# In the FFN steps of a fused transformer block, gate and up products go round three PSUM banks, and the fourth serves the row maxima as their third bank

## The chip, the cores and the metric

One Trainium2 chip, one core. The metric is the device time of one execution in microseconds (us); lower is better. Engines are named as in the profile: PE is TensorE, DVE is VectorE, ACT is ScalarE, POOL is GpSimd, SP issues the DMAs.

## The reference, cut to what matters

```python
x  = L0_attn_x                                    # (4, 1024, 256) fp32
xn = layernorm(x)
# branch 1: causal attention (16 heads of 16, 4 key/value heads, rope), then a mixture of 8 experts, top 2
s  = attn_and_moe(xn)
# branch 2: a gated FFN whose weights are -1, 0 or 1
g  = einsum('th,ih->ti', xn, gate_w) * gate_s     # 256 -> 704
u  = einsum('th,ih->ti', xn, up_w)  * up_s
f  = einsum('ti,hi->th', silu(g) * u, down_w) * down_s
out = x + s * silu(f)
```

In the attention, `softmax(logits * scale)` is over the causal keys of each query; the kernel takes each row's maximum off the logits before it takes the exponential.

## The kernel before

**One pass per batch entry.** A `body(b)` runs four times, once for each of the 4 batch entries (L = 1024 tokens, as 2 chunks of 512 columns, CHUNKS = 2). Every engine has its own instruction list in program order, and semaphores (`wait_ge`, `then_inc`) tie the lists together. A body has four stages: rope and the stacking of q and k, beside FFN steps 0 to 5; the row maxima of the first groups, beside FFN steps 6 to 11; scores, exponentials and values, beside the remaining row maxima; the experts, with what prepares the next body.

**FFN steps.** The loop over `j` in `range(CHUNKS * FM)` (12 steps, L1517 to L1549) has one step for each chunk and each block of 128 hidden units. PE makes the gate product (L1523, helper `three`, L1318: four 512-column matmuls, as the low halves of these weights are zero), then the up product (L1538, four matmuls), then `down(j - 1)` (L1494, four matmuls into `ps_acc`). ACT takes silu of the gate product into `sgf` (L882). DVE multiplies the up product into it (L1139, counted by `fh_done`). ACT rounds that to `hd_hi` (L891), POOL makes the rest `hd_lo` (L752, `flo_done`), and `down(j)` waits for `flo_done` (L1496). After the last step, `down(11)` (L1549) stands alone; the exponentials' table load and the scores come behind it.

**Row maxima.** To know each row's maximum, PE makes the logits once ahead of time in pieces of at most 512 columns ("max" steps, L1392, for the causal corner with a mask product, L1396), and DVE reduces each from PSUM: L1096 without, L1093 with an added mask. An "mrow" step turns the finished maxima (PE L1405, DVE copy L1109) once POOL has split them into three bf16 parts (L723 to L726, `mpart_done`). The pieces are numbered n = 0, 1, 2, ... in order (`spare[s]`; "turn" steps of the attention output are numbered along later). The first 36 run inside FFN steps 6 to 11, six to a step (`early[j]`). PE places them so: one behind the gate product, one in the middle of the up product, one behind it, one ahead of each half of `down(j - 1)`, one at the end. DVE does the first two of the six, then the multiply L1139, then the other four. n = 15 and n = 27 are the two mrow steps among the 36.

**Banks.** PSUM is `ps_spare` (2 banks), `ps_main` (4), `ps_acc` (2). In the FFN steps, gate products alternate between `ps_main` 0 and 1, up products between 2 and 3. Piece n goes into `ps_spare` bank n % 2, so PE may only issue it when DVE is done with piece n - 2 (`bank_free`, L1372; semaphore `max_used`). In the score stage, scores use all four banks of `ps_main` in two pairs (L1567).

Before its up product of step 0, PE waits until the last body's products with the FFN factor have been taken (`gmul_done`, L1532).

Of the kernel before, what the change touches and what calls it, by code (L numbers as in the profile page):

```python
# [7 lines left out]
P = 128  # L8
# [16 lines left out]
CH = 512  # L25
# [160 lines left out]
def build(nc, x, w_q, w_k, w_v, w_o, attn_w, moe_w, gate_w, w1, w3, w2,  # L186
# [15 lines left out]

    def bank_of(s):
        return 1 if s == last_turn else spare[s] % 2

    ctx = ExitStack()
    with ctx:
# [251 lines left out]
        def gate_bank(c, u):  # L459
            return ps_main[:, 2 + u, :] if c else ps_spare[:, 1, :]  # L460

        def qkv_bank(i):
# [319 lines left out]
        def _(act):  # L782
# [61 lines left out]
            def body(b):  # L844
# [24 lines left out]
                for j in range(CHUNKS * FM):  # L869
                    c, m = divmod(j, FM)  # L870
                    if 1 <= j <= TILES // 2:
                        part_hi(2 * j - 2)
                    if 2 * j + 2 < TILES:
                        take_qkv(b, 2 * j + 2)
                    if 1 <= j <= TILES // 2:
                        part_mid(2 * j - 2)
                    if c and m == 1:
                        ffn_tail(c - 1)
                    act.wait_ge(fg_ps.sem, fg_ps.at(b, j + 1))
                    if j >= 2:  # L880
                        act.wait_ge(flo_done.sem, flo_done.at(b, j - 1))
                    nc.scalar.activation(sgf[:, j % 2, :], ps_main[:, j % 2, :], ACT.Silu, scale=scale_g[:, m:m + 1])\  # L882
                        .then_inc(fsil_done.sem, 1)
                    if 1 <= j <= TILES // 2:
                        part_hi(2 * j - 1)
                    if 2 * j + 3 < TILES:
                        take_qkv(b, 2 * j + 3)
                    act.wait_ge(fh_done.sem, fh_done.at(b, j + 1))
                    if j >= 2:
                        act.wait_ge(fd_ps.sem, fd_ps.at(b, j - 1))  # L890
                    nc.scalar.activation(hd_hi[:, j % 2, :], sgf[:, j % 2, :], ACT.Copy).then_inc(fhi_done.sem, 1)  # L891
                    if 1 <= j <= TILES // 2:
                        part_mid(2 * j - 1)
# [65 lines left out]
        def _(dve):  # L959
# [71 lines left out]
            def body(b):  # L1031
# [50 lines left out]
                def spare_step(s):  # L1082
                    if s[0] == "max":
# [7 lines left out]
                        if masked_on_vector(units[c][u]):  # L1091
                            o = ps_spare[:, bank_of(s), 0:kn]
                            last = nc.vector.tensor_tensor_reduce(o, o, causal[:, CH - kn:CH], 1.0, LOWEST,  # L1093
                                                                  ALU.add, ALU.max, dst)
                        else:
                            last = nc.vector.reduce_max(  # L1096
                                dst, ps_spare[:, bank_of(s), 0:nj * kn].rearrange("p (j n) -> p j n", j=nj), AX_X)
                        last.then_inc(max_used.sem, 1)
# [4 lines left out]
                    elif s[0] == "mrow":  # L1103
# [3 lines left out]
                        if h >= 2:  # L1107
                            dve.wait_ge(mrow_in[h % 2].sem, mrow_in[h % 2].at(b, 16 * (h // 2)))
                        nc.vector.tensor_copy(mrow[:, g % 2, :],  # L1109
                                              ps_spare[0:GH * MROWS, bank_of(s), :].bitcast(BF16)[:, 0:CH])\  # L1110
                            .then_inc(max_used.sem, 1)
                    elif s[0] == "turn":
                        _, g, c = s
                        dve.wait_ge(max_ps.sem, max_ps.at(b, spare[s] + 1))
                        src = ps_spare[:, bank_of(s), :].rearrange("p (t j e) -> p t j e", t=CT, j=GH)
                        if (g, c) != (0, 0):

                            dve.wait_ge(max_used.sem, max_used.at(b, spare[("turn", *GROUPS[turn_of(g, c) - 1])] + 1))
                        link(nc.vector.reciprocal(rden[:, :, :], src[:, :, :, HD]))  # L1119
                        for t in range(CT):  # L1120
                            o = ao[:, c * CT + t, g * GH * HD:(g + 1) * GH * HD].rearrange("p (j e) -> p j e", j=GH)
                            last = nc.vector.tensor_tensor(
                                o, src[:, t, :, 0:HD],
                                rden[:, t, :].rearrange("p (j a) -> p j a", a=1).to_broadcast([P, GH, HD]), ALU.mult)
                        last.then_inc(max_used.sem, 1)

                for j in range(CHUNKS * FM):
# [6 lines left out]
                    for s in early[j][:2]:  # L1134
# [3 lines left out]
                    dve.wait_ge(fsil_done.sem, fsil_done.at(b, j + 1))  # L1138
                    nc.vector.scalar_tensor_tensor(out=sgf[:, j % 2, :], in0=ps_main[:, 2 + j % 2, :],  # L1139
                                                   scalar=scale_u[:, m:m + 1], in1=sgf[:, j % 2, :],  # L1140
# [170 lines left out]
        def _(pe):  # L1311
# [45 lines left out]
            def body(b, whole):  # L1357
# [14 lines left out]
                def bank_free(s):  # L1372

                    n = spare[s]
                    if n == 0:
                        pe.wait_ge(pr_done.sem, pr_done.at(b, TILES))
                    elif n >= 2:
                        pe.wait_ge(max_used.sem, max_used.at(b, n - 1))

                def spare_step(s):  # L1380
                    if s[0] == "max":
# [7 lines left out]
                        for n, j in enumerate(heads):  # L1389
                            o = ps_spare[:, bank_of(s), n * kn:(n + 1) * kn]  # L1390
                            diag = k0 + kn == (qt + 1) * P and not masked_on_vector(units[c][u])
# [7 lines left out]
                    elif s[0] == "mrow":  # L1399
                        _, g, c = s  # L1400
                        pe.wait_ge(mpart_done.sem, mpart_done.at(b, turn_of(g, c) + 1))
                        bank_free(s)
                        o = ps_spare[0:GH * MROWS, bank_of(s), :].bitcast(BF16)
                        for t in range(CT):
# [3 lines left out]
                    elif s[0] == "turn":  # L1408
# [4 lines left out]
                        for t in range(CT):  # L1413
                            ins = nc.tensor.transpose(ps_spare[:, bank_of(s), t * P:(t + 1) * P],  # L1414
                                                      ot[:, h % 2, t * P:(t + 1) * P], ident[:, :])
# [101 lines left out]
                for j in range(CHUNKS * FM):  # L1517
# [3 lines left out]
                    if j >= 2:  # L1521
                        pe.wait_ge(fsil_done.sem, fsil_done.at(b, j - 1))
                    three(ps_main[:, j % 2, :], fgate, xnT, w_of, x_of, range(KD),  # L1523
                          without="a" if whole else None).then_inc(fg_ps.sem, 1)
# [4 lines left out]
                    for s in early[j][:1]:  # L1529
                        spare_step(s)  # L1530
                    if j == 0:
                        pe.wait_ge(gmul_done.sem, gmul_done.at(b, 0))  # L1532
                    elif j >= 2:
                        pe.wait_ge(fh_done.sem, fh_done.at(b, j - 1))
                    for k in range(KD):
                        for s in early[j][1:2] if k else []:
                            spare_step(s)
                        ins = three(ps_main[:, 2 + j % 2, :], fup, xnT, w_of, x_of, [k], first=(k == 0),  # L1538
                                    last=(k == KD - 1), without="a" if whole else None)
# [11 lines left out]
                for s in [m for seg in segments(late) for m in micro_steps(seg)]:  # L1551
                    if s[0] == "score":
# [11 lines left out]
                        elif n == 0:  # L1564
                            pe.wait_ge(fh_done.sem, fh_done.at(b, CHUNKS * FM))
                        for j in range(2):
                            ins = nc.tensor.matmul(ps_main[:, 2 * pr + j, 0:w],  # L1567
# [132 lines left out]
```

## Time and profile before

| | us |
|---|---|
| median of 3 runs | 1133.51 (1132.45 to 1134.74) |
| the profiled execution's own time | 1132.98 |
| its span (first to last instruction) | 1131.3 |
| PE busy in the span | 1037.8 (92%) |
| DVE busy | 850.2 (75%) |
| ACT busy | 583.5 (52%) |
| POOL busy | 366.8 (32%) |

The span is what the trace covers; 1.7 us of the execution lie around it. Rows of a timeline begin with an instruction's start in us from the span's start and its length; a bracket at the end is the idle time of its engine before it and what ended that. PE's matmuls are pipelined, and their modelled lengths overlap: the pace of PE is read from the starts of successive rows, not from the lengths. The four bodies start some 272 us apart; the rows are of the second body unless their times say otherwise.

### The profile page before, as it was taken

The numbers are of one execution on the slowest core, as the hardware profiler recorded it, in microseconds if no ns is written. First come the engines' busy times: TensorE is split into PE (matmuls) and PEld (weight loads), VectorE is DVE, ScalarE is ACT, GpSimd is POOL, SyncE is SP. The second block draws the span as 40 slices with busy tenths as digits, with TensorE's granted clock in tenths as the row PEclk, the third lists the DMA queues.
The fourth block names the chain that finished last, engine by engine and source line by source line (L and its number), as shares of the span: only waits on it lengthen the run. The fifth ranks groups of instructions, "written<-read, shape, count | busy, mean of one in ns | idle before, by whom it ended". The sixth has DMA issues, their size and how long they took to land.

```text
span 1131.3 us, 18730 instructions
## 1 busy us (share of the span) xinstructions
PE 1037.8 (92%) x6530; PEld 626.4 (55%) x6530; DVE 850.2 (75%) x2176; ACT 583.5 (52%) x902; POOL 366.8 (32%) x691
## 2 busy tenths in 40 slices
PE   2788999999989999899998999999999999999997
PEld 2654343278865334348885434336887543433886
DVE  5778888467878888727887888845788788883687
ACT  5744565734363665673345465564435356557342
POOL 5343312234343321222543342213344333122342
PEclk9999999999999999999999999999999999999999
DMA  8290000000158000000128300000013900000002
GB/s 216 68 122 10 2 1 2 20 20 19 62 90 83 2 2 2 2 20 19 38 76 105 37 1 3 1 21 19 1 61 80 113 2 2 1 2 20 20 20 76
DMA packets 49777, 41.32 MB, mean 37 GB/s; under 512 B 9680, under 2 KB 49168, under 8 KB 49680
## 3 DMA queue, kind: packets, MB, share of 16 engines
q1 hardware_dynamic: 49680, 40.08, 19.5%
q8 instruction: 54, 0.88, 0.3%
q14 instruction: 43, 0.35, 0.1%
HBM read 19.74 MB, written 4.19 MB: 21 GB/s over the span
## 4 chain that ended last, share of the span: by engine, by line
PE 66%; DVE 18%; issue 7%; ACT 5%; POOL 3%; SPq 0%; DMA 0%; DVEq 0%; ACTq 0%; POOLq 0%
PE ps_main L1318 20%; PE ps_acc L1318 9%; PE ps_acc L1593 9%; PE ps_spare L1392 9%; PE ps_main L1567 6%; PE ps_spare L1318 6%; DVE mxa L1096 5%; DVE ps_spare L1093 4%; ACT pexp L933 3%; DVE sgf L1139 2%; PE ps_spare L1414 1%; PE ps_spare L1396 1%; POOL hd_lo L752 1%; PE ps_spare L1327 1%; DVE rb L1060 1%
## 5 line engine op out<-in xcount | busy, mean ns | idle before, releaser
L933 ACT ACTIVATE pexp<-ps_main 128x1024 f32<-128x1024 f32 (+3 forms) x384 | 293.2, 809 | 173.0 <-PE ps_main L1567 170.7
L1392 PE MATMUL ps_spare<-ks,qs 96*128 96x512 bf16 (+3 forms) x768 | 228.4, 331 | 31.5 <-DVE mxa L1096 11.7
L1096 DVE TENSOR_REDUCE mxa<-ps_spare 128x1 f32<-128x512 f32 (+2 forms) x304 | 199.7, 686 | 47.8 <-PE ps_spare L1392 27.3
L765 POOL TENSOR_SCALAR_AFFINE_SELECT pexp<-pexp 128x256 f32<-128x256 f32 x256 | 102.2, 407 | 355.8 <-ACT pexp L933 353.6
L1392 PEld LDWEIGHTS ps_spare<-ks,qs 96*128 96x128 bf16 x768 | 71.7, 97 | 218.7 <-DVE mxa L1096 79.8
L1567 PE MATMUL ps_main<-qs,ks 99*128 99x512 bf16 (+3 forms) x768 | 175.4, 327 | 5.0 <-ACT pexp L933 4.6
L1093 DVE CUSTOM_DVE_ANT_0 ps_spare<-ps_spare,causal 128x384 f32<-128x384 f32 (+1 forms) x256 | 157.4, 639 | 19.8 <-PE ps_spare L1392 17.0
L1593 PE MATMUL ps_acc<-pexp,vt 128*32 128x512 f32 (+3 forms) x1536 | 163.9, 498 | 2.6 <-POOL pexp L765 2.4
L773 POOL TENSOR_TENSOR gu_lo<-sgm,gu_hi 128x512 fp32r<-128x512 f32 x64 | 82.8, 1293 | 168.8 <-ACT gu_hi L952 124.7
L952 ACT ACTIVATE gu_hi<-sgm 128x512 fp32r<-128x512 f32 x64 | 40.5, 633 | 125.4 <-DVE sgm L1294 125.4
L1567 PEld LDWEIGHTS ps_main<-qs,ks 99*128 99x128 bf16 x768 | 65.6, 98 | 69.9 <-ACT pexp L933 33.7
L752 POOL TENSOR_TENSOR hd_lo<-sgf,hd_hi 128x512 fp32r<-128x512 f32 x48 | 61.5, 1282 | 112.5 <-ACT hd_hi L891 112.4
L1194 DVE SCALAR_TENSOR_TENSOR x<-ps_acc,shares,x 128x256 f32<-128x256 f32 x176 | 74.2, 477 | 4.0 <-PE ps_acc L1318 1.9
L1294 DVE TENSOR_TENSOR sgm<-ps_main,sgm 128x512 f32<-128x512 f32 x64 | 43.9, 686 | 26.1 <-PE ps_main L1318 20.1
L947 ACT ACTIVATE sgm<-ps_main 128x512 f32<-128x512 f32 x64 | 38.2, 597 | 47.2 <-PE ps_main L1318 47.1
L891 ACT ACTIVATE hd_hi<-sgf 128x512 fp32r<-128x512 f32 x48 | 30.3, 631 | 60.2 <-DVE sgf L1139 60.2
L1593 PEld LDWEIGHTS ps_acc<-pexp,vt 128*32 128x32 f32 x1536 | 30.5, 108 | 55.8 <-issue 35.8
L1318 PE MATMUL ps_main<-hmT_hi,wg_hi 128*128 128x512 f32 x128 | 53.4, 417 | 0.0
L1119 DVE RECIPROCAL rden<-ps_spare 128x16 f32<-128x16 f32 x32 | 8.2, 258 | 59.0 <-PE ps_spare L1414 59.0
L677 POOL TENSOR_TENSOR ra<-qk,cos_t 128x256 f32<-128x256 f32 x64 | 34.2, 560 | 56.1 <-DVE qk L1066 35.4
L1318 PE MATMUL ps_main<-hmT_hi,wu_hi 128*128 128x512 f32 x128 | 52.3, 409 | 0.0
L882 ACT ACTIVATE sgf<-ps_main,scale_g 128x512 f32<-128x512 f32 x48 | 32.8, 683 | 37.0 <-PE ps_main L1318 37.0
(217 smaller groups left out, 2219.8 us busy)
## 6 DMA issues: line engine op xcount, KB each, us to landing
xr<-in_L_attn_x_dram SPq DMA_DIRECT2D x100, 128.0 KB, 2.2
qs<-qkT SPq DMA_DIRECT2D x96, 128.0 KB, 7.6
out_dram<-x SPq DMA_DIRECT2D x16, 256.0 KB, 2.3
ks<-qkT SPq DMA_DIRECT2D x48, 64.0 KB, 6.0
stage_w<-in_L_attn_w_dram SPq DMA_DIRECT2D x4, 512.0 KB, 5.1
stage_w<-in_L_attn_w_dram SPq DMA_DIRECT2D x1, 1024.0 KB, 6.0
stage_w<-in_L_ffn_gate_w_dram SPq DMA_DIRECT2D x1, 704.0 KB, 6.9
stage_w<-in_L_ffn_up_w_dram SPq DMA_DIRECT2D x1, 704.0 KB, 8.5
```

What stands on the lines that cost most here:

```text
L752: nc.gpsimd.tensor_tensor(hd_lo[:, j % 2, :], sgf[:, j % 2, :], hd_hi[:, j % 2, :].bitcast(F32), ALU.subtract).then_inc(flo_done.sem, 1)
L765: nc.gpsimd.affine_select(out=v, in_=v, compare_op=ALU.is_ge, fill=0.0, base=0, pattern=[[0, 2], [1, P]], channel_multiplier=-1)\
L773: nc.gpsimd.tensor_tensor(gu_lo[:, n % 3, :], sgm[:, n % 2, :], gu_hi[:, n % 3, :].bitcast(F32), ALU.subtract).then_inc(mlo_done.sem, 1)
L933: nc.scalar.activation(pexp[:, n % 4, :, 0:w], ps_main[:, 2 * pr:2 * pr + 2, 0:w], ACT.Exp, scale=SCALE).then_inc(exp_done.sem, 1)
L1093: last = nc.vector.tensor_tensor_reduce(o, o, causal[:, CH - kn:CH], 1.0, LOWEST, ALU.add, ALU.max, dst)
L1096: last = nc.vector.reduce_max(dst, ps_spare[:, bank_of(s), 0:nj * kn].rearrange("p (j n) -> p j n", j=nj), AX_X)
L1194: last = nc.vector.scalar_tensor_tensor(out=x1[:, i, :], in0=down_bank(n, u)[:, t * D:(t + 1) * D], scalar=shares[:, c, 2 * u + t, e:e + 1 ...
L1294: nc.vector.tensor_tensor(sgm[:, s, :], ps_main[:, 2 + s, :], sgm[:, s, :], ALU.mult)\
L1318: ins = nc.tensor.matmul(out_ap, a_sel(a[x], k), b_sel(bb[y], k), start=first and n == 0, stop=last and n == len(todo) - 1, skip_group_che ...
L1392: ins = nc.tensor.matmul(o, qs[0:SROWS, c, g * GH + j, (qt - c * CT) * P:(qt - c * CT + 1) * P], ks[0:SROWS, g, k0:k0 + kn], start=True, s ...
L1567: ins = nc.tensor.matmul(ps_main[:, 2 * pr + j, 0:w], ks[0:SROWS + MROWS, g, kt * P:(kt + 1) * P], qs[0:SROWS + MROWS, c, g * GH + 2 * pr ...
L1593: ins = nc.tensor.matmul(ps_acc[j * VW:(j + 1) * VW, h % 2, q0:CH], vt[:, kt, g, :], pexp[:, (2 * n + j // 2) % 4, j % 2, 0:CH - q0], star ...
```

## The change

FFN products go round banks 0, 1 and 2 of `ps_main` (gate j in bank 2j % 3, up j in bank (2j + 1) % 3). Bank 3 of `ps_main` becomes a third bank for the first 36 pieces (n % 3 in place of n % 2); from n = 36 on, pieces use the two banks of `ps_spare` again. The waits follow: piece n < 36 waits for piece n - 3; the gate product of step j >= 2 waits for the DVE multiply of step j - 2 in place of the silu of step j - 2; the up product of step j >= 1 waits for the silu of step j - 1 in place of the multiply of step j - 2; the wait for `gmul_done` moves from the up product of step 0 to the gate product of step 1; and the second pair of the first score waits until the last piece in bank 3 has been reduced.

```diff
-    def bank_of(s):
-        return 1 if s == last_turn else spare[s] % 2
+    in_ffn = sum(len(e) for e in early)
+    bank, freed_by, user = {}, {}, {}
+    for s, n in spare.items():
+        bank[s] = 1 if s == last_turn else n % 3 if n < in_ffn else n % 2
+        freed_by[s] = user.get(bank[s])
+        user[bank[s]] = n
+    third_last = user[2]
...
+        def ffn_bank(j, up):
+            return ps_main[:, (2 * j + up) % 3, :]
+
+        def spare_bank(s):
+            return ps_spare[:, bank[s], :] if bank[s] < 2 else ps_main[:, 3, :]
...
                 def bank_free(s):
 
-                    n = spare[s]
-                    if n == 0:
+                    if spare[s] == 0:
                         pe.wait_ge(pr_done.sem, pr_done.at(b, TILES))
-                    elif n >= 2:
-                        pe.wait_ge(max_used.sem, max_used.at(b, n - 1))
+                    elif freed_by[s] is not None:
+                        pe.wait_ge(max_used.sem, max_used.at(b, freed_by[s] + 1))
...
                     if j >= 2:
-                        pe.wait_ge(fsil_done.sem, fsil_done.at(b, j - 1))
-                    three(ps_main[:, j % 2, :], fgate, xnT, w_of, x_of, range(KD),
+                        pe.wait_ge(fh_done.sem, fh_done.at(b, j - 1))
+                    elif j:
+                        pe.wait_ge(gmul_done.sem, gmul_done.at(b, 0))
+                    three(ffn_bank(j, 0), fgate, xnT, w_of, x_of, range(KD),
                           without="a" if whole else None).then_inc(fg_ps.sem, 1)
...
-                    if j == 0:
-                        pe.wait_ge(gmul_done.sem, gmul_done.at(b, 0))
-                    elif j >= 2:
-                        pe.wait_ge(fh_done.sem, fh_done.at(b, j - 1))
+                    if j:
+                        pe.wait_ge(fsil_done.sem, fsil_done.at(b, j))
                     for k in range(KD):
                         for s in early[j][1:2] if k else []:
                             spare_step(s)
-                        ins = three(ps_main[:, 2 + j % 2, :], fup, xnT, w_of, x_of, [k], first=(k == 0),
+                        ins = three(ffn_bank(j, 1), fup, xnT, w_of, x_of, [k], first=(k == 0),
                                     last=(k == KD - 1), without="a" if whole else None)
...
                             pe.wait_ge(fh_done.sem, fh_done.at(b, CHUNKS * FM))
+                        if n == 1:
+                            pe.wait_ge(max_used.sem, max_used.at(b, third_last + 1))
```

The silu (L882), the multiply (L1139), and PE's and DVE's piece steps (L1092, L1098, L1109, L1115, L1390, L1403, L1414) name the new banks through `ffn_bank` and `spare_bank`. No instruction that computes is added, removed or reordered.

## Rows read from the trace of the kernel before

**Rows 1.** Chain of work that ended last, its shares by engine

```profile
PE 66%; DVE 18%; issue 7%; ACT 5%; POOL 3%; SPq 0%; DMA 0%; DVEq 0%; ACTq 0%; POOLq 0%
```

**Rows 2.** Windows of steps 6, 7, 8, 11: length, engines' busy us, clock, DMA share

```profile
338.90:344.08 5.18, 4.80 (x32) 2.90 (x31) 3.37 (x8) 1.95 (x3) 1.84 (x2) 1.00 1.18 122
344.08:349.49 5.41, 4.82 (x27) 2.85 (x27) 4.82 (x15) 2.48 (x4) 1.83 (x2) 1.00 1.19 113
349.49:354.54 5.05, 4.82 (x31) 2.84 (x29) 3.93 (x10) 1.32 (x2) 1.68 (x6) 1.00 1.18 114
...
365.00:370.57 5.57, 4.99 (x27) 2.87 (x26) 4.91 (x15) 1.32 (x2) 2.06 (x3) 1.00 0.01 2
```

**Rows 3.** PE timeline, step 6: pieces n = 4 and 5

```profile
343.43 0.34 PE L1392 MATMUL ps_spare<-ks,qs 96*128 96x384 bf16 x1 [0.38 <-DVE mxa L1096]
...
344.08 0.34 PE L1392 MATMUL ps_spare<-ks,qs 96*128 96x384 bf16 x1
```

**Rows 4.** PE timeline, step 7: pieces 7, 8, 9, 10, a down matmul, piece 11

```profile
345.85 0.39 PE L1392 MATMUL ps_spare<-ks,qs 96*128 96x512 bf16 x1
...
346.54 0.39 PE L1392 MATMUL ps_spare<-ks,qs 96*128 96x512 bf16 x1
347.18 0.38 PE L1392 MATMUL ps_spare<-ks,qs 96*128 96x512 bf16 x1 [0.26 <-DVE mxa L1093]
...
348.36 0.39 PE L1392 MATMUL ps_spare<-ks,qs 96*128 96x512 bf16 x1 [0.33 <-DVE mxa L1093]
...
348.82 0.40 PE L1318 MATMUL ps_acc<-hd_lo,fdown_hi 128*128 128x512 f32 x1
349.06 0.23 PE L1392 MATMUL ps_spare<-ks,qs 96*128 96x128 bf16 x1
```

**Rows 5.** DVE timeline, step 7: piece 7, the multiply, piece 8

```profile
346.28 0.70 DVE L1093 CUSTOM_DVE_ANT_0 ps_spare<-ps_spare,causal 128x512 f32<-128x512 f32 x1
...
346.89 0.74 DVE L1139 SCALAR_TENSOR_TENSOR sgf<-ps_main,scale_u,sgf 128x512 f32<-128x512 f32 x1
347.56 0.69 DVE L1093 CUSTOM_DVE_ANT_0 ps_spare<-ps_spare,causal 128x512 f32<-128x512 f32 x1
```

**Rows 6.** PE timeline, step 8: pieces 14, 15, a down matmul, pieces 16, 17

```profile
352.27 0.34 PE L1392 MATMUL ps_spare<-ks,qs 96*128 96x384 bf16 x1
352.78 0.38 PE L1405 MATMUL ps_spare<-identb,mpart 128*12 128x128 bf16 x4 [0.18 <-DVE mxa L1096]
...
353.44 0.40 PE L1318 MATMUL ps_acc<-hd_lo,fdown_hi 128*128 128x512 f32 x1
353.88 0.34 PE L1392 MATMUL ps_spare<-ks,qs 96*128 96x384 bf16 x1
...
354.52 0.34 PE L1392 MATMUL ps_spare<-ks,qs 96*128 96x384 bf16 x1
```

**Rows 7.** DVE timeline, step 8: piece 13

```profile
351.94 0.69 DVE L1096 TENSOR_REDUCE mxa<-ps_spare 128x2 f32<-128x512 f32 x1 [0.18 <-PE ps_spare L1396]
```

**Rows 8.** Step 11: PE piece 31

```profile
366.75 0.39 PE L1392 MATMUL ps_spare<-ks,qs 96*128 96x512 bf16 x1
```

**Rows 9.** Step 11: DVE multiply

```profile
367.79 0.75 DVE L1139 SCALAR_TENSOR_TENSOR sgf<-ps_main,scale_u,sgf 128x512 f32<-128x512 f32 x1
```

**Rows 10.** After step 11: the weight load of down(11), its engine's wait

```profile
370.61 0.19 PEld L1318 LDWEIGHTS ps_acc<-hd_hi,fdown_hi 128*128 128x128 f32 x1 [0.20 <-POOL hd_lo L752]
```

**Rows 11.** ACT timeline: the silu of step 4

```profile
334.31 0.67 ACT L882 ACTIVATE sgf<-ps_main,scale_g 128x512 f32<-128x512 f32 x1
```

**Rows 12.** PE timeline: the up product of step 5

```profile
336.21 0.39 PE L1318 MATMUL ps_main<-xnT_hi,fup_hi 128*128 128x512 f32 x1
```

**Rows 13.** POOL timeline: the last part of the first maxima

```profile
350.64 0.27 POOL L726 TENSOR_TENSOR mpart<-mres,mpart 128x16 bf16<-128x16 f32 x1
```

**Rows 14.** Window at the start of step 5 of the last body, columns as in Rows 2

```profile
879.00:881.00 2.00, 2.00 (x7) 1.62 (x6) 1.39 (x3) 1.49 (x3) 0.00 (x0) 0.50 1.18 113
```

**Rows 15.** PE timeline, step 4 of the last body: after a wait

```profile
876.74 0.52 PE L1366 MATMUL ps_spare<-ident,qk 128*128 128x128 f32 x3 [1.69 <-DVE rr L1073]
```

More of the change, by code:

```diff
@@ L881, in body @@
                         act.wait_ge(flo_done.sem, flo_done.at(b, j - 1))
-                    nc.scalar.activation(sgf[:, j % 2, :], ps_main[:, j % 2, :], ACT.Silu, scale=scale_g[:, m:m + 1])\
+                    nc.scalar.activation(sgf[:, j % 2, :], ffn_bank(j, 0), ACT.Silu, scale=scale_g[:, m:m + 1])\
                         .then_inc(fsil_done.sem, 1)
@@ L1091, in spare_step @@
                         if masked_on_vector(units[c][u]):
-                            o = ps_spare[:, bank_of(s), 0:kn]
+                            o = spare_bank(s)[:, 0:kn]
                             last = nc.vector.tensor_tensor_reduce(o, o, causal[:, CH - kn:CH], 1.0, LOWEST,
@@ L1096, in spare_step @@
                             last = nc.vector.reduce_max(
-                                dst, ps_spare[:, bank_of(s), 0:nj * kn].rearrange("p (j n) -> p j n", j=nj), AX_X)
+                                dst, spare_bank(s)[:, 0:nj * kn].rearrange("p (j n) -> p j n", j=nj), AX_X)
                         last.then_inc(max_used.sem, 1)
@@ L1109, in spare_step @@
                         nc.vector.tensor_copy(mrow[:, g % 2, :],
-                                              ps_spare[0:GH * MROWS, bank_of(s), :].bitcast(BF16)[:, 0:CH])\
+                                              spare_bank(s)[0:GH * MROWS, :].bitcast(BF16)[:, 0:CH])\
                             .then_inc(max_used.sem, 1)
@@ L1114, in spare_step @@
                         dve.wait_ge(max_ps.sem, max_ps.at(b, spare[s] + 1))
-                        src = ps_spare[:, bank_of(s), :].rearrange("p (t j e) -> p t j e", t=CT, j=GH)
+                        src = spare_bank(s)[:, :].rearrange("p (t j e) -> p t j e", t=CT, j=GH)
                         if (g, c) != (0, 0):
@@ L1138, in body @@
                     dve.wait_ge(fsil_done.sem, fsil_done.at(b, j + 1))
-                    nc.vector.scalar_tensor_tensor(out=sgf[:, j % 2, :], in0=ps_main[:, 2 + j % 2, :],
+                    nc.vector.scalar_tensor_tensor(out=sgf[:, j % 2, :], in0=ffn_bank(j, 1),
                                                    scalar=scale_u[:, m:m + 1], in1=sgf[:, j % 2, :],
@@ L1389, in spare_step @@
                         for n, j in enumerate(heads):
-                            o = ps_spare[:, bank_of(s), n * kn:(n + 1) * kn]
+                            o = spare_bank(s)[:, n * kn:(n + 1) * kn]
                             diag = k0 + kn == (qt + 1) * P and not masked_on_vector(units[c][u])
@@ L1402, in spare_step @@
                         bank_free(s)
-                        o = ps_spare[0:GH * MROWS, bank_of(s), :].bitcast(BF16)
+                        o = spare_bank(s)[0:GH * MROWS, :].bitcast(BF16)
                         for t in range(CT):
@@ L1413, in spare_step @@
                         for t in range(CT):
-                            ins = nc.tensor.transpose(ps_spare[:, bank_of(s), t * P:(t + 1) * P],
+                            ins = nc.tensor.transpose(spare_bank(s)[:, t * P:(t + 1) * P],
                                                       ot[:, h % 2, t * P:(t + 1) * P], ident[:, :])
```

## The prediction

> **What bounds the kernel now.** I read the chain of waits first. PE holds 66% of the chain and DVE 18% [rows 1], so time is won where PE stands still for DVE. Then I read the windows of FFN steps 6 to 11, the only ones with row maxima in them. Steps 7 and 8 take 5.41 and 5.05 us, while PE is busy for 4.82 in each [rows 2]; PE stands still there for 0.2 to 0.5 us at a time, at the same places in every body. Last I read both timelines of such a step, to see what ends each wait. Before pieces n = 4, 9, 10 and 15 PE is released by a DVE reduction [rows 3, 4, 6], which is the two-bank rule: piece n needs piece n - 2 out. DVE is no steady bound. It is busy for 4.82 of 5.41 us in step 7 but 3.93 of 5.05 in step 8 [rows 2], and before piece 13 it waits for PE itself [rows 7]. Each engine waits for the other in turn, which a third bank can smooth.
>
> **Pace without waits, on PE.** Piece 10 to piece 11 is 0.70 us, and holds one 512-column piece and two down matmuls; a down matmul is 0.24 (348.82 to 349.06), so a 512-column piece is 0.22 [rows 4]. Piece 16 to 17 is 0.64 with the same two matmuls, so a 384-column piece is 0.16 [rows 6].
>
> **Step 6.** Pieces 3 and 4 wait; 5 does not. Piece 4 goes out at 343.43, when piece 2 is out, and piece 5 at 344.08 [rows 3]. With three banks it is piece 5 that needs piece 2, and DVE is not faster, so piece 5 goes out at 343.43. Gain 0.65.
>
> **Step 7.** Piece 9 comes 0.64 behind piece 8 where 0.22 would do: wait 0.42. Piece 10 comes 1.18 behind piece 9 where 0.70 would do: wait 0.48 [rows 4]. Both go, 0.90. What is late next is piece 11, which needs piece 8. PE would go from piece 7 to 11 in 0.69 + 0.22 + 0.70 + 0.70 = 2.31 us [rows 4]. DVE starts piece 7 0.43 behind its issue, the multiply 0.61 later, piece 8 another 0.67 later, and PE has that bank 0.80 after that (347.56 to 348.36) [rows 4, 5]: 2.51 us. New wait 0.20, gain 0.70.
>
> **Step 8.** Piece 15 comes 0.51 behind piece 14 where 0.16 would do: 0.35. Piece 16 comes 0.20 behind the end of a down matmul at 353.44 + 0.24 [rows 6]. Both go, 0.55. Late next would be piece 17, which needs piece 14. That one is released at 353.88, 1.61 behind its issue; PE arrives after 0.16 + 0.90 + 0.64 = 1.70 [rows 6]. No wait, but only 0.09 to spare. Gain 0.55. Piece 15 also needs POOL's parts: these are ready at 350.91 [rows 13], and piece 15 would come at 352.78 - 0.65 - 0.70 - 0.35 = 351.08, while POOL's work, which follows the multiply of step 7, comes some 0.65 earlier too. It stays hidden with some 0.8 us to spare.
>
> **Steps 9 and 10** repeat 7 and 8, instruction for instruction and in the length of their windows: 0.70 and 0.55.
>
> **Step 11 gives nothing.** Behind it stands down(11), which needs the multiply, ACT's rounding and POOL's rest. The multiply starts 1.04 behind piece 31 [rows 8, 9] (0.43 until DVE reads it, 0.61 for the piece, as in step 7), and down(11) 2.82 behind the multiply [rows 9, 10]. That 3.86 has no bank wait of pieces 32 to 35 in it. PE comes to down(11) 0.90 - 0.20 sooner and waits there 0.20 + 0.70 = 0.90 in place of today's 0.20 [rows 10]. So the step keeps its 5.57 us [rows 2].
>
> **The other parts.** The up product of step j waits for the silu one step back. The tightest case is step 5: that silu ends at 334.98 and the product begins at 336.21 [rows 11, 12], 1.23 to spare. Cost 0; if the cover went, PE would pay what lies beyond. The gate product's wait for the multiply two steps back is already implied by `down(j - 2)`, which PE has passed. The wait for `gmul_done` moves to a later place and can only cost less. The wait ahead of the first score's second pair is for piece 35; by then PE has itself waited for piece 38, for the sake of piece 40: 0. Reads and writes of another `ps_main` bank: DVE's multiply reads `ps_main` today in 0.74 to 0.75 us and reductions read `ps_spare` in 0.69 [rows 5, 7, 9]. I take 0, and bound it by 0.05 either way for each piece in bank 3. Behind down(11) everything hangs on it (table load, exponentials, pieces 36 on, which have two banks as before); the q and k transfers are over by then (DMA share 0.01 in step 11 against 1.18 in step 8 [rows 2]). So the gain is carried whole.
>
> **Sum.** 0.65 + 0.70 + 0.55 + 0.70 + 0.55 = 3.15 us a body, 12.6 us for four. The profiled execution took 1132.98 us (span 1131.3), which gives 1120.4; the median of the runs is 0.5 above it, so on the median 1120.9.
>
> **Unknowns.** The new waits before pieces 11 and 23 could vanish (0.40 a body more: 3.55, or 1119.3) or grow. Pieces 17 and 29 have 0.09 to spare; 0.05 more for each piece on DVE, over the three or four pieces between, would cost up to 0.2 at each of the four places, so 2.35 a body, or 1124.1. The granted clock matters too. In the last body it is 0.50, the level of 1.2 GHz, for a window of 2.0 us [rows 14], after PE had idled 1.69 us [rows 15]; in the windows of rows 2 it is 1.00. That window costs up to half its length, 1.0 us. An earlier start of each body may move such a fall away (1.0 less) or bring one more (1.0 more).
>
> **Rivals.**
> - *DVE is late by one more piece (9 in 100).* In each of steps 6 to 10 half of the wait comes back at the next piece. For it: 4.82 of 5.41 us busy in step 7. Against: 3.93 of 5.05 in step 8 [rows 2] and the idle time in rows 7. It gives 6.3 us: 1127.2.
> - *More banks, no gain (4 in 100).* DVE's own rate sets the stage, and PE's waits only move from the bank to down(j - 1) or on. That needs DVE without gaps; rows 7 show one. It gives 1133.5. The Trainium skill, "TensorE: Matmul & The Clock Gate", section on how clock oscillation bites in real kernels, tells of a kernel in which double-buffering PSUM brought nothing further; by that rule the sum would be 0.
> - *Slower by the clock (3 in 100).* Place: the wait ahead of down(11), now 0.9 us, beside short waits before it. If TensorE fell to its lower level there and stayed through steps 6 to 11, its busy time of 4.80 to 4.99 a step [rows 2] would take about twice as long: some 29 us a body more, less the 5 or so of waits that would then be covered, so about 24, or 1133.5 + 96 = 1230. It decides against the change from 3.15 us a body lost, that is from some 6 us at the lower level in each body. For it: rows 14 and 15, a fall behind an idle time of 1.69. Against: the waits of 0.2 to 0.5 us of today [rows 4, 6] with 1.00 granted in each window of rows 2, and the change makes PE's work denser, not thinner. The same page of the Trainium skill has a section on a second failure of the clock, in which cycling matmuls through PSUM banks left small idle times and the clock went up and down; by that rule this time would be the one to expect. Here the trace disagrees so far, with its 1.00.
> - *It does not do what it says.* Would need another wait to stand behind the bank's. The only candidates are silu (1.23 to spare) and POOL's parts (0.8), both above; it is part of the case without gain.
>
> **How the numbers follow.** The main case has 84 in 100, at 1120.9. By itself it runs from 1117.8 (3.55 a body, a little more from faster hand-overs, one clock fall less) to 1125.2 (2.35 a body and one clock fall more), and holds some 80 within it. The cases left out are the three rivals with 16, and the main case's own tails with 4. A difference of 0.2%, 2.3 us, is about what a measurement of this kernel can tell from no change. Faster by more than that: the main case and the first rival, 93. Within it: 4. Slower: 3.
>
> **What would show it.** In the trace after: the stretch from the start of step 6 to down(11) at 28.5 us in place of 31.67 (338.90 to 370.57 [rows 2]); no idle time on PE before pieces 9, 10, 15, 16; some 0.2 before 11 and 23; 0.9 before down(11) with POOL as its releaser; windows of steps 7 to 10 all near 4.7 and 4.5 us; body to body 3.15 us shorter. Wrong would be: idle time before pieces 17 and 29, before an up product with ACT as releaser, or before piece 15 with POOL; a score stage longer than before; or a clock under 1.00 in these steps.

## The result, and the profile after

The kernel after takes 1122.16 us (median of 4 runs, 1120.41 to 1122.43), the kernel before 1133.24 beside it (4 runs, 1132.45 to 1134.74): a ratio of 0.9898 with a 95% interval of 0.9887 to 0.991, so 11.1 us less. The profiled execution of after took 1120.41 us, its span is 1118.7. In the traces each body is 2.90 us shorter between the start of step 6 and down(11), where the forecast had 3.15.

The chain by engine, of the kernel after:

```profile
PE 66%; DVE 15%; issue 8%; ACT 5%; POOL 4%; SPq 0%; DMA 0%; DVEq 0%; POOLq 0%; ACTq 0%
```

DVE's share falls from 18% to 15% [rows 1]; no other share moves by more than a point.

The windows of steps 6 to 11 of the second body, each from the first matmul of its gate product to that of the next, the last one to down(11); columns as in rows 2:

```profile
336.01:340.54 4.53, 4.53 (x32) 2.97 (x31) 2.73 (x5) 1.95 (x3) 1.28 (x1) 1.00 1.18 125
340.54:345.21 4.67, 4.63 (x27) 2.82 (x27) 4.60 (x14) 2.48 (x4) 1.72 (x2) 1.00 1.19 112
345.21:349.83 4.62, 4.62 (x31) 2.82 (x29) 4.21 (x12) 1.32 (x2) 1.94 (x6) 1.00 1.18 116
349.83:354.59 4.76, 4.63 (x27) 2.83 (x27) 4.25 (x14) 1.32 (x2) 1.71 (x2) 1.00 1.17 122
354.59:359.20 4.61, 4.61 (x32) 2.82 (x29) 4.13 (x12) 1.32 (x2) 1.87 (x6) 1.00 0.38 41
359.20:364.78 5.58, 4.84 (x28) 2.84 (x27) 5.07 (x16) 1.32 (x2) 2.51 (x3) 1.00 0.01 2
```

PE now fills steps 6, 8 and 10 by these windows, and stands still in 7 and 9 and at the end of 11. Within step 6 a wait of 0.04 is left before piece 5, which comes 0.69 behind piece 4 where 0.65 would do [rows 3]. DVE's busy time in these six windows falls little, from 25.76 to 24.98 us, while their length falls from 31.67 to 28.77. Against 5.18, 5.41 and 5.05 for steps 6, 7 and 8 [rows 2] that is 0.65, 0.74 and 0.43 less. Step 11 is as long as before, and PE's clock is granted in full throughout.

The PE timeline of step 7: pieces 8, 9 and 10, a down matmul, and the first matmul of piece 11.

```profile
342.95 0.39 PE L1402 MATMUL ps_main<-ks,qs 96*128 96x512 bf16 x1
343.18 0.38 PE L1402 MATMUL ps_spare<-ks,qs 96*128 96x512 bf16 x1
...
343.87 0.39 PE L1402 MATMUL ps_spare<-ks,qs 96*128 96x512 bf16 x1
...
344.33 0.40 PE L1329 MATMUL ps_acc<-hd_lo,fdown_hi 128*128 128x512 f32 x1
344.76 0.23 PE L1402 MATMUL ps_main<-ks,qs 96*128 96x128 bf16 x1
```

Piece 9 follows piece 8 in 0.23 us and piece 10 follows it in 0.69, where it had been 0.64 and 1.18 [rows 4]. Both waits are gone. A new one stands before piece 11: the down matmul is through at 344.33 + 0.24 = 344.57, piece 11 comes at 344.76, so 0.19. No bracket marks it, since the modelled lengths of the matmuls overlap; it shows in the starts. The DVE timeline has the path to it: piece 7, the multiply, piece 8.

```profile
342.68 0.70 DVE L1104 CUSTOM_DVE_ANT_0 ps_spare<-ps_spare,causal 128x512 f32<-128x512 f32 x1
...
343.29 0.75 DVE L1150 SCALAR_TENSOR_TENSOR sgf<-ps_main,scale_u,sgf 128x512 f32<-128x512 f32 x1
343.96 0.69 DVE L1104 CUSTOM_DVE_ANT_0 ps_main<-ps_main,causal 128x512 f32<-128x512 f32 x1
```

Piece 7 is on PE at 342.25, on DVE 0.43 later, the multiply 0.61 later, piece 8 0.67 later, and piece 11 may go 0.80 after that: the 2.51 of the forecast, link by link.

The PE timeline of step 8: pieces 14 and 15, a down matmul, pieces 16 and 17.

```profile
347.98 0.34 PE L1402 MATMUL ps_main<-ks,qs 96*128 96x384 bf16 x1
348.25 0.39 PE L1415 MATMUL ps_spare<-identb,mpart 128*12 128x128 bf16 x4
...
348.91 0.40 PE L1329 MATMUL ps_acc<-hd_lo,fdown_hi 128*128 128x512 f32 x1
349.14 0.34 PE L1402 MATMUL ps_spare<-ks,qs 96*128 96x384 bf16 x1
...
349.79 0.34 PE L1402 MATMUL ps_main<-ks,qs 96*128 96x384 bf16 x1
```

Piece 15, the mrow step, comes 0.27 behind piece 14, where 0.51 [rows 6] had been and 0.16 was forecast. Piece 16 stands right behind the down matmul, and piece 17 comes 0.65 later, without a wait. POOL's parts for piece 15 are ready at 347.04 + 0.27 = 347.31, 0.94 ahead of it.

The end of step 11, both timelines: the multiply on DVE, the rest on POOL, the last part of piece 35 and then down(11) on PE.

```profile
361.97 0.75 DVE L1150 SCALAR_TENSOR_TENSOR sgf<-ps_main,scale_u,sgf 128x512 f32<-128x512 f32 x1
...
363.46 1.26 POOL L763 TENSOR_TENSOR hd_lo<-sgf,hd_hi 128x512 fp32r<-128x512 f32 x1 [3.05 <-PE ps_acc L1329]
```

```profile
363.86 0.22 PE L1406 MATMUL ps_main<-causal,identb 128*128 128x128 bf16 x1
364.78 0.50 PE L1329 MATMUL ps_acc<-hd_hi,fdown_hi 128*128 128x512 f32 x1 [0.70 <-POOL hd_lo L763]
```

down(11) starts 2.81 behind the multiply, as before [rows 9, 10], and PE waits for it: 0.70 by the modelled end of piece 35, some 0.86 by PE's pace (0.06 for the last matmul).

### The profile page after: what moved, and what is told of

It reads as the page before. It is cut to its first block, busy times and chain, and to the rows that moved or that the text cites. A ratio compares the mean times of both kernels' runs of the same rounds, so it can differ in the third digit from the quotient of the medians.

```text
span 1118.7 us, 18730 instructions
## 1 busy us (share of the span) xinstructions
PE 1030.3 (92%) x6530; PEld 623.4 (56%) x6530; DVE 846.4 (76%) x2176; ACT 583.9 (52%) x902; POOL 368.0 (33%) x691
## 4 chain that ended last, share of the span: by engine, by line
PE 66%; DVE 15%; issue 8%; ACT 5%; POOL 4%; SPq 0%; DMA 0%; DVEq 0%; POOLq 0%; ACTq 0%
PE ps_main L1329 20%; PE ps_acc L1329 10%; PE ps_acc L1605 9%; PE ps_spare L1402 8%; PE ps_main L1579 6%; PE ps_spare L1329 6%; DVE mxa L1107 5%; ACT pexp L944 3%; DVE ps_spare L1104 3%; POOL hd_lo L763 2%; PE ps_spare L1424 2%; PE ps_spare L1406 1%; PE ps_spare L1338 1%; DVE rb L1071 1%; PE ps_main L1402 1%
## 5 line engine op out<-in xcount | busy, mean ns | idle before, releaser
L1402 PE MATMUL ps_spare<-ks,qs 96*128 96x512 bf16 (+3 forms) x680 | 208.3, 339 | 22.5 <-DVE mxa L1107 10.2
L1107 DVE TENSOR_REDUCE mxa<-ps_spare 128x1 f32<-128x512 f32 (+2 forms) x288 | 188.7, 686 | 44.1 <-PE ps_spare L1402 27.3
L1402 PEld LDWEIGHTS ps_spare<-ks,qs 96*128 96x128 bf16 x680 | 63.4, 97 | 188.9 <-DVE mxa L1107 72.8
L1104 DVE CUSTOM_DVE_ANT_0 ps_spare<-ps_spare,causal 128x384 f32<-128x384 f32 (+1 forms) x224 | 138.7, 643 | 15.7 <-PE ps_spare L1402 13.3
L1329 PE MATMUL ps_acc<-hd_hi,fdown_hi 128*128 128x512 f32 x96 | 47.0, 489 | 5.2 <-POOL hd_lo L763 5.2
```

The costliest lines, as they stand in the source:

```text
L1107: last = nc.vector.reduce_max(dst, spare_bank(s)[:, 0:nj * kn].rearrange("p (j n) -> p j n", j=nj), AX_X)
L1329: ins = nc.tensor.matmul(out_ap, a_sel(a[x], k), b_sel(bb[y], k), start=first and n == 0, stop=last and n == len(todo) - 1, skip_group_che ...
L1402: ins = nc.tensor.matmul(o, qs[0:SROWS, c, g * GH + j, (qt - c * CT) * P:(qt - c * CT + 1) * P], ks[0:SROWS, g, k0:k0 + kn], start=True, s ...
```

## The experiments

Medians of the kernel before on the chips used: 1132.54 us (first four runs), 1132.58 (next four), 1132.32 (last three). Where a step is given, it is of the second body.

**One part alone: the FFN products' ring.** The waits and banks of gate and up products as in the change, the pieces in two banks as before.

```diff
-        bank[s] = 1 if s == last_turn else n % 3 if n < in_ffn else n % 2
+        bank[s] = 1 if s == last_turn else n % 2
```

> The FFN products go round three banks as in the change, but the pieces keep two banks (n % 2) and the fourth bank of ps_main stays empty in the FFN steps. Theory (the whole gain is the pieces' third bank, the ring of FFN products costs and gives nothing): the time of the kernel before, 1133.2 us within 1; from the first gate product of step 6 to down(11) as before. Rival (part of the gain or a loss comes from the FFN ring, its moved waits for silu and for gmul_done): more than 2 us off 1133.2.

Measured: 1132.94 us (10 runs), ratio 1.0004 (0.9994 to 1.0014). Steps 6 to 10 take 5.18, 5.38, 5.06, 5.41 and 5.06 us, as in the kernel before. Its PE timeline of step 7, pieces 8, 9 and 10, has the old waits:

```profile
346.49 0.39 PE L1401 MATMUL ps_spare<-ks,qs 96*128 96x512 bf16 x1
347.12 0.38 PE L1401 MATMUL ps_spare<-ks,qs 96*128 96x512 bf16 x1 [0.24 <-DVE mxa L1103]
...
348.30 0.39 PE L1401 MATMUL ps_spare<-ks,qs 96*128 96x512 bf16 x1 [0.33 <-DVE mxa L1103]
```

So all of the gain is the pieces' third bank. The ring only makes room for it, and costs nothing.

**One bank more: pieces in four banks.** From step 6 on gate products use bank 0 and up products bank 1 of `ps_main`, and piece n goes to bank n % 4. Before step 6 the FFN products use the banks of the kernel before. The waits follow (not among the lines shown): from step 7 on a gate product waits for the silu of the step just before it, an up product for the multiply of the step just before it.

```diff
-        bank[s] = 1 if s == last_turn else n % 3 if n < in_ffn else n % 2
+        bank[s] = 1 if s == last_turn else n % 4 if n < in_ffn else n % 2
...
-            return ps_main[:, (2 * j + up) % 3, :]
+            return ps_main[:, up if j >= EARLY_FROM else 2 * up + j % 2, :]
```

> From step 6 on FFN products use two banks (gate 0, up 1) and pieces go round four. Theory (what is left of bank waits after the change are the waits of 0.19 and 0.28 before pieces 11 and 23; step 11 is held by the multiply, the rounding and the rest): steps 7 and 9 shorter by 0.2 to 0.3 each, step 11 unchanged, 0.47 us a body, so some 1.9 us under the kernel after: 1120.3. Rival (VectorE is now the engine that sets the stage, a deeper queue only moves the wait): within 0.5 us of the kernel after. Second rival (gate and up wait for the silu and multiply of the step just before): slower than the kernel after, with idle time before gate or up products.

Measured: 1118.91 us (1118.18 to 1119.36), ratio 0.9883 (0.9867 to 0.99), which is 2.7 under the kernel after as timed on that chip (below). Its windows of steps 7, 8 and 9:

```profile
339.63:344.12 4.49, 4.49 (x27) 2.82 (x27) 4.42 (x14) 2.49 (x5) 1.52 (x2) 1.00 1.20 114
344.12:348.73 4.61, 4.61 (x32) 2.82 (x29) 4.40 (x12) 1.32 (x2) 2.13 (x6) 1.00 1.18 114
348.73:353.22 4.49, 4.49 (x27) 2.82 (x27) 3.98 (x12) 1.32 (x2) 1.44 (x2) 1.00 1.17 120
```

PE is busy from end to end in each. Steps 7 and 9 lose their last waits (4.49 for 4.67 and 4.76), but step 8 stays at 4.61: with three banks it had no wait left. So its missing 0.12 us of gain is not a bank wait but PE's own pace there. The stretch from step 6 to down(11) is 28.25 us, 0.52 under the 28.77 of after: about 0.17 from step 7, 0.26 from step 9 and 0.05 from step 6. Both rivals fall, as the time is lower and no gate or up product waits. In the first body alone step 9 takes 4.65: piece 21, ahead of `down(8)`, comes 0.16 later there, with POOL's `hd_lo` as releaser.

**More cover ahead of down(11), three banks.** Pieces 36 and 37 are put ahead of down(11).

```diff
-    part = lead[EARLY * (j - EARLY_FROM):EARLY * (j - EARLY_FROM + 1)] if j >= EARLY_FROM else []
+    last = TAIL if j == CHUNKS * FM - 1 else 0
+    part = lead[EARLY * (j - EARLY_FROM):EARLY * (j - EARLY_FROM + 1) + last] if j >= EARLY_FROM else []
```

> Pieces 36 and 37 move ahead of down(11), into the wait of 0.9 us there; all else as after. Theory (that wait is real loss, PE has nothing else to do): down(11) starts up to 0.3 us later, because piece 37 needs piece 34 out, but 0.7 us of pieces are off the stretch behind it and pieces 38 to 40 come 1.0 us sooner; the score stage ends 0.7 to 1.0 us sooner in each body, 3 to 4 us in all: 1118.5. Rival (the first exponentials hang on down(11) by the FFN's last silu and the table load): no gain, or 0.3 us a body lost: 1122 to 1123.5.

Measured: 1120.43 us (1120.07 to 1122.64), ratio 0.9901 (0.9884 to 0.9917): no difference from the kernel after that the intervals show. A body is 0.2 us shorter in the trace. The theory is wrong in its size, and the rival's account is the better one. Piece 37 waits for DVE, so down(11) comes 5.85 behind the start of step 11 in place of 5.58; and what follows down(11) hangs on ACT, as its timeline shows (the silu of the FFN's output, the table load, the first exponentials) and PE's next to it:

```profile
366.95 1.27 ACT L873 ACTIVATE gsil<-ps_acc,down_s 128x512 f32<-128x512 f32 x2 [2.88 <-PE ps_acc L1330]
368.23 1.28 ACT L812 ACT_TABLE_LOAD   x1
```

```profile
370.70 0.50 PE L1580 MATMUL ps_main<-qs,ks 99*128 99x384 bf16 x2 [0.85 <-ACT pexp L945]
```

In the kernel after, PE stands for DVE behind down(11), 0.45 and 0.35, and only 0.16 at this place. With the two pieces moved, the waits for DVE shrink to 0.16 and 0.18, and PE waits 0.85 for the exponentials instead.

**The kernel after once more**, on the same chip as the three above.

> The kernel after itself, beside the others on one chip. Expected 1122.2 within 1. What it is to tell: how the time of one run goes with the granted clock of that run. Theory (the runs differ by falls of the clock in the early FFN steps, and the gain of 11.6 us by the bodies' lengths is the same in all): runs at a clock of 0.998 take 1120.4, runs at 0.991 take 1122.2, as in the four runs so far. Rival (the clock has nothing to do with it): no order between clock and time.

Measured: 1121.6 us (1120.85 to 1122.52), ratio 0.9908 (0.9892 to 0.9925). Its runs are in the order that the theory names: 1120.85 at a mean granted clock of 0.998, 1121.40 and 1121.80 at 0.991, 1122.52 at 0.989. The other kernels do not keep to it. With the ring alone the run at 0.998 took 1133.57, the second slowest of ten, and one at 0.994 took 1131.84. With four banks the run at 0.997 is the slowest of four, 1119.36. So the mean clock of a run does not foretell its time, and that the clock makes the kernel after's runs differ is not shown.

**A lighter DVE, two banks, then three.** DVE reduces a quarter of each of the first 36 pieces, in the kernel before and in the kernel after. The multiply in between stays whole. The row maxima are then incomplete and the output is wrong. So that the exponentials stay finite, a constant in POOL's scale of queries and keys goes from `EPS` to 1e4 (not among the lines shown).

```diff
+                            if spare[s] < 36:
+                                o = o[:, kn - P:kn]
...
+                            if spare[s] < 36:
+                                v = v[:, :, 0:P // nj]
```

> The kernel before, with VectorE's reductions of the first 36 pieces cut to a quarter of their columns (the rest of each row is left out of its maximum; the queries' and keys' scale is made small by a constant so that exponentials stay finite). Theory (the gain of the change is time in which TensorE waits for reductions, so with short reductions the bank count matters little; what stays with two banks is the multiply between two reductions, about 0.2 to 0.3 us in each of steps 6, 7, 9, 11 and 0.1 in 8 and 10): some 9 us under the kernel before, 1124, and 3 to 5 us over the same with three banks. Rival (the gain comes from where the banks lie, not from waiting for reductions): 1131 or more, and 11 us over the same with three banks.

> The kernel after with the same cut. Theory: the new waits before pieces 11, 23 and 35 go (0.47 us a body, as with four banks), and down(11) comes 0.1 to 0.2 us sooner as the multiply of step 11 no longer stands behind a whole reduction: 2 to 2.5 us under the kernel after, 1119. Rival (VectorE's rate still sets the stage after the change): 5 us or more under the kernel after.

Measured: 1122.59 us with two banks (1122.32 to 1123.43, ratio 0.9914, 0.9898 to 0.9931), and 1118.10 with three (1117.34 to 1118.31, ratio 0.987, 0.9854 to 0.9887). The windows of steps 7 and 8, with two banks:

```profile
341.13:345.97 4.84, 4.66 (x28) 2.85 (x27) 2.74 (x14) 2.48 (x4) 1.82 (x2) 1.00 1.18 111
345.97:350.68 4.71, 4.71 (x32) 2.81 (x29) 2.47 (x9) 1.32 (x2) 1.76 (x6) 1.00 1.18 115
```

and with three:

```profile
339.93:344.43 4.50, 4.50 (x28) 2.83 (x27) 2.63 (x14) 2.48 (x4) 1.67 (x2) 1.00 1.18 112
344.43:349.03 4.60, 4.60 (x31) 2.81 (x29) 2.46 (x9) 1.32 (x2) 1.99 (x6) 1.00 1.19 114
```

With two banks DVE idles for over 2 us of each step from 6 to 10, and PE still waits, 0.34 in step 7 (4.84 against 4.50) and 0.11 in step 8. A third bank takes both away. The rivals fall: lighter reductions alone bring 10 us on two banks, and only 3.5 under the kernel after on three. From step 6 to down(11) the third bank is worth 29.22 - 28.11 = 1.11 us where DVE is light, and 2.90 where it has its full work. So most of the wait, 1.79 of 2.90, hangs on the length of DVE's reductions; the other 1.11 stays with two banks and short reductions, where the round trip still has the whole multiply in it. And 4.50 and 4.60 are the same floor that four banks reached with DVE at full work: step 8 is PE's pace.

**A short chain to down(11).** The kernel after, with POOL's rest of step 11 for 8 of 512 columns. In the other columns down(11) takes the rest that step 9 left in that buffer.

```diff
-                    nc.gpsimd.tensor_tensor(hd_lo[:, j % 2, :], sgf[:, j % 2, :], hd_hi[:, j % 2, :].bitcast(F32),
+                    n = 8 if j == CHUNKS * FM - 1 else CH
+                    nc.gpsimd.tensor_tensor(hd_lo[:, j % 2, 0:n], sgf[:, j % 2, 0:n],
```

> The kernel after, but POOL's rest of step 11 (1.28 us) is cut to 8 of its 512 columns, so that down(11) of each body uses an old rest in the other columns; nothing else changes. Theory (step 11 gained nothing because down(11) waits for multiply, rounding and rest, and the exponentials hang on down(11)): PE reaches down(11) without a wait or nearly so, 0.8 us sooner, and all behind it moves along: 3.3 us under the kernel after, 1118.3. Rival (the score stage's start is held by something else as well, as the run with pieces 36 and 37 ahead of down(11) gained only 0.15 us a body): less than 1.5 us.

Measured: 1117.67 us (1117.22 to 1118.10), ratio 0.9868 (0.9852 to 0.9885), 3.9 under the 1121.6 of the kernel after. Its POOL and PE rows at the end of step 11:

```profile
362.81 0.20 POOL L764 TENSOR_TENSOR hd_lo<-sgf,hd_hi 128x8 fp32r<-128x8 f32 x1 [3.06 <-PE ps_acc L1331]
```

```profile
362.79 0.23 PE L1404 MATMUL ps_main<-ks,qs 96*128 96x128 bf16 x1
...
363.23 0.48 PE L1331 MATMUL ps_acc<-hd_hi,fdown_hi 128*128 128x512 f32 x1
```

down(11) follows piece 35 in 0.44 us, with no wait. It is 4.68 behind the start of step 11 (358.55) in place of 5.58, so 0.90 a body, or 3.6 of the 3.9. The wait ahead of down(11) was thus real, of the forecast size, and on the path: what stands behind it starts that much sooner.

**Four banks, and two pieces ahead of down(11).** The second and third edits together.

> Four banks for the pieces and pieces 36 and 37 ahead of down(11). Theory (with four banks piece 37 needs piece 33, not 34, so both fit into the wait at down(11) without delaying it, and the 0.42 us a body that the run with three banks gained behind down(11) is kept whole): 1.7 us under the run with four banks alone, 1117.2. Rival (the start of the exponentials hides it, as it hid most of it with three banks): within 0.6 us of the four banks alone.

Measured: 1117.01 us (1116.94 to 1117.4), ratio 0.9864 (0.9847 to 0.988). With four banks the two pieces do not hold down(11) up: it comes 5.59 behind step 11's start. From down(11) to the next body's step 0 it is 210.48 us for 210.80. That is 0.32 a body, 1.3 in four, where the medians differ by 1.9. The theory said 1.7, its rival at most 0.6.

**down(11) in another order.** The kernel after, but down(11) makes its two products with the rounded half first, and waits for POOL's rest only ahead of the two others.

```diff
+                    if j == CHUNKS * FM - 1:
+                        pe.wait_ge(fhi_done.sem, fhi_done.at(b, j + 1))
...
+                        for k, x, y in high_low:
+                            if (k, y) == (0, 1):
+                                pe.wait_ge(flo_done.sem, flo_done.at(b, j + 1))
```

> The kernel after, but down(11) starts with its two products of the rounded half, which need ACT's rounding alone, and waits for POOL's rest only ahead of the two others; same work, correct sums. Theory (the wait of 0.9 us at down(11) is a chain, of which the last 1.28 us is POOL's): 0.47 us of matmuls fit into the wait, down(11) ends and all behind it starts 0.47 us sooner in each body: 1.9 us under the kernel after, 1119.7. Rival (the score stage's start is held elsewhere): within 0.5 us of the kernel after.

Measured: 1119.06 us (1118.78 to 1119.83), ratio 0.9882 (0.9867 to 0.9897), some 2.5 under the kernel after. The two pairs on PE:

```profile
364.03 0.71 PE L1513 MATMUL ps_acc<-hd_hi,fdown_hi 128*128 128x512 f32 x2
...
364.93 0.73 PE L1513 MATMUL ps_acc<-hd_lo,fdown_hi 128*128 128x512 f32 x2 [0.19 <-POOL hd_lo L763]
```

The first pair fills part of the wait. A body is 0.45 us shorter, which is about two matmuls of 0.24, or 1.8 in four bodies, as the theory had it.

**All together**, with one piece ahead of down(11), and with two.

> Four banks, down(11) with the rounded half first, and piece 36 ahead of it. Theory: four banks alone took 1118.9; 0.47 us a body sooner at down(11), piece 36 (0.35 us) inside what is left of the wait: 0.75 us a body, 1115.9. Rival (either of the two fills the wait, together they bring no more than the better one): 1117.0, as with pieces 36 and 37.

> The same with pieces 36 and 37 ahead of down(11). Theory: PE is now 0.3 us later at the end of down(11) than with piece 36 alone, so the exponentials start later, but one more piece is off the stretch behind: 1116.2, within 1 us of the one before. Rival (the exponentials' start decides alone): 1.2 us slower than the one before.

Measured: 1115.44 us (1114.88 to 1115.73, ratio 0.9849, 0.9836 to 0.9862) and 1115.30 (1115.07 to 1115.65, ratio 0.9848, 0.9834 to 0.9861). The two can't be told apart, so the rival that priced the second piece at 1.2 us is wrong. down(11) does come 0.38 later with it (5.21 for 4.83), and the stretch from there to the next body is 0.28 to 0.32 shorter. The first of them also rules out its rival, by which the two parts together bring no more than the better one (1117.0). Both are some 0.6% under the kernel after and 1.5% under the one before.

## Why the prediction was right, and where it missed

**The mechanism held.** The two-bank rule was what PE waited on: with the ring alone the waits stay, with the third bank those before pieces 4, 9, 10, 15 and 16 go. The other parts cost nothing, as forecast: the ring alone is at 1.0004, no up product waits for a silu, POOL's parts do not hold piece 15, and pieces 17 and 29 do not wait.

**Step 6** was to give 0.65 and gave 0.65. **Step 7** was to give 0.70 and gave 0.72 (0.74 by the windows, whose edges in rows 2 are off by some hundredths), with the new wait before piece 11 at 0.19 for 0.20.

**Steps 8 and 10 are the terms that were mis-sized.** They were to give 0.55 each and gave 0.43 and 0.44. The failed link is "Piece 15 comes 0.51 behind piece 14 where 0.16 would do": it comes 0.27 behind. The 0.16 was a 384-column piece's own pace, taken between two such pieces [rows 6]; in front of the mrow step, four small matmuls with another stationary operand, it is 0.27. The bank wait hid that in the trace of before. The runs with four banks and with a light DVE show it is no bank wait: step 8 stays at 4.60 to 4.61. That is 0.23 us a body of the missing 0.25. What makes the 0.27 is not shown: the mrow step has other operands than a piece of 384 columns, and it also has more to wait for (POOL's rest for `down(7)`, `mpart_done`, the bank). No run tells these apart.

**Step 9** was to give 0.70 and gave 0.65. The wait before piece 23 is 0.28 in place of 0.20: piece 20 starts on DVE at 353.26 and piece 23 on PE 0.90 later (354.16), where step 7 has 0.80. The failed link is that step 9 repeats step 7 "instruction for instruction". Piece 23 is the first to use the stacked q of the second half of the heads, so its program waits for their transfer (`stack_in`) and for its bank, where piece 11 waits for the bank alone. The rows of piece 11 and of piece 23, each with DVE's last instruction on the piece whose bank it takes:

```profile
344.56 0.14 DVE L1104 DVE_READ_ACCUMULATOR2_ANT mxa<- 128x1 f32 x1
...
344.76 0.10 PEld L1402 LDWEIGHTS ps_main<-ks,qs 96*128 96x128 bf16 x1 [0.47 <-DVE mxa L1104]
...
353.87 0.14 DVE L1104 DVE_READ_ACCUMULATOR2_ANT mxa<- 128x1 f32 x1
...
354.13 0.10 PEld L1402 LDWEIGHTS ps_main<-ks,qs 96*128 96x128 bf16 x1 [0.53 <-issue]
```

Piece 11 starts 0.06 behind DVE's end (344.70), piece 23 0.15 behind it (354.01). The kernel before has the same two delays. Its piece 10, with its bank alone to wait for, comes 0.05 behind DVE's end (348.17 + 0.14 = 348.31) [rows 4]. Its piece 9, which stands behind the wait for POOL's rest too, comes 0.15 behind it (346.89 + 0.14 = 347.03) [rows 4], and so does piece 15, with three waits (351.94 + 0.69 = 352.63) [rows 6, 7]. So the second wait is the likely cause; no run leaves it out. With four banks the bank is free early, and the cost is gone.

**Step 11** kept its length (5.58 for 5.57), and the wait ahead of down(11) is some 0.86 for 0.90, with POOL as releaser. Cutting POOL's part gave 0.90 a body back, which is the forecast's figure.

**The sum.** 0.65 + 0.72 + 0.43 + 0.65 + 0.44 + 0.01 = 2.90 a body, 11.6 for four, in place of 12.6. The median of 1122.16 is 1.3 above the forecast of 1120.9, inside the range; 1.0 of that is the mis-sized terms.

**The clock** was put down as worth up to 1.0 us either way, and the trace bears this out for the profiled pair. The profiled execution of before has two falls, in its first body and in its last ([rows 14] is in the second). The first, in windows of 2 us:

```profile
42.00:44.00 2.00, 2.00 (x8) 1.59 (x7) 0.94 (x2) 1.98 (x5) 2.00 (x4) 0.60 0.00 0
44.00:46.00 2.00, 2.00 (x9) 1.88 (x8) 2.00 (x10) 1.24 (x3) 0.29 (x2) 0.55 0.00 0
```

The stretch from step 0 to step 6 is 30.39 us in the last body of before and 29.69 in that of after, whose clock stays up; so the second fall cost 0.7. The profiled spans differ by 12.6 us (1131.3 to 1118.7): 11.6 from the steps, and of the rest 0.7 from the second fall. Of the first body, step 0 to step 6 is 35.11 us in before and 34.90 in after, 0.2 more. Not every fall costs time: with the ring alone the clock of that stretch is 0.92, by a fall from 27 to 37 us, and it takes 34.88. The other three runs of after had a mean granted clock of 0.989 to 0.991, the profiled one 0.998, and took 1.7 to 2.0 us more. Where their clock fell can't be seen, as they have no trace, and the other kernels show no such order of clock and time. So the cause of the 0.3 us that the mis-sized terms do not explain stays open.

**The rivals.** That half of each wait comes back at the next piece fell with steps 8 and 10, which have no wait left, and step 6, which has 0.04. No gain, and slower by the clock, fell with the 0.9898 and with a granted clock of 1.00 in all six windows. The window behind the wait at down(11), 364.78 to 370.00, has 1.00 too. The Trainium skill, "TensorE: Matmul & The Clock Gate", section "HAM oscillation — how this bites in real kernels", tells of a kernel in which PSUM double-buffering gave nothing further; here, where two banks were there already, a third gave 1.0%, so this case disagrees. The same page of the Trainium skill, section "A second HAM failure mode: psum-queue depth-cycling", tells of small gaps and a clock that goes up and down when matmuls go round PSUM banks; here the trace disagrees, as the gaps of 0.2 to 0.3 us before pieces 11 and 23 left the clock at 1.00.

## What to carry to other kernels

Where two engines hand PSUM banks to each other and each in turn waits for the other, count the banks before you make either engine faster: a third bank gave more (2.90 us a body) than a DVE with a quarter of the elements to read on two banks (31.67 - 29.22 = 2.45), and the second extra bank gave 0.52 more. The first two differ in the traces only; the intervals of their medians overlap. Follow the gain to the first wait that the change does not touch, here a chain through ACT and POOL, and look whether some of the waiting instruction's own work needs only the chain's earlier link. Do not take two steps for equal because their windows are: compare what each instruction waits for. Price a piece behind a removed wait by a row with the same neighbour, as the wait hides what the pair costs.

## What was not expected of the hardware

- A 384-column piece among the FFN's matmuls adds 0.16 us to PE's time, but it is 0.27 from such a piece to the four small transposes of an mrow step.
- Where DVE's release of the bank came last, pieces 9, 15 and 23, whose programs wait for two or three semaphores, came 0.15 us behind it; pieces 10 and 11, with one, came 0.05 to 0.06 behind it.
- The lower clock comes in short falls that move from run to run. Those in a later body lie at one place, some 25 us behind its step 0 (in the last body of before, in the third of the short chain's run), and each costs up to 0.7 us (step 0 to step 6: 30.33 to 30.40 us in place of 29.7).
